# Taking the row maxima off inside ScalarE's exponential in the last three units of an attention kernel

**Profiler page.** The page is one execution under the profiler, slowest core; times in us unless marked ns, Lnnn a source line. Parts: engine busy times, 40 slices in busy tenths (PEclk is TensorE's granted clock), DMA queues, the critical chain, the costliest instruction groups (busy, mean ns, idle before and its releaser), DMA issues. The chain is left out here.

```text
span 110.5 us, 4021 instructions; the slowest of 8 cores (109.6 to 110.5 us)
## 1 busy us (share of the span) xinstructions
PE 99.9 (90%) x1416; PEld 81.2 (73%) x1416; DVE 103.8 (94%) x351; ACT 94.1 (85%) x257; POOL 86.4 (78%) x146
## 2 busy tenths in 40 slices
PE   5899799999899999999999999999999999996700
PEld 1337577887778797879798989797888897974600
DVE  5785989999999999999999999999999999999992
ACT  4655999999899899989898898998999887859950
POOL 6950399599999999999687999798999747569770
PEclk9999999999999999999999999999999999999996
DMA  3789100000000000000000000000000000000000
GB/s 84 90 183 328 34 0 6 3 9 0 3 0 6 0 0 6 0 6 0 0 9 3 0 6 0 0 6 0 0 6 0 9 0 3 9 0 0 0 0 0
DMA packets 1408, 2.23 MB, mean 20 GB/s; under 512 B 309, under 2 KB 1005, under 8 KB 1389
## 3 DMA queue, kind: packets, MB, share of 16 engines
q1 hardware_dynamic: 1309, 1.90, 7.2%
q10 hardware_dynamic: 80, 0.09, 0.2%
HBM read 1.99 MB, written 0.00 MB: 18 GB/s over the span
## 5 line engine op out<-in xcount | busy, mean ns | idle before, releaser
L384 POOL TENSOR_TENSOR probs<-expd,rsum_own 120x480 f32<-120x480 f32 (+1 forms) x36 | 32.5, 925 | 1.5 <-POOL rsum_own L372 0.2
L534 ACT ACTIVATE y_hi<-y_ps 128x480 f16<-128x480 f32 (+1 forms) x36 | 18.9, 538 | 4.9 <-PE s_ps L1198 2.3
L395 POOL TENSOR_TENSOR rstd<-var_eps,minus_half 120x4 f32<-120x4 f32 (+1 forms) x18 | 17.2, 958 | 6.4 <-ACT var_eps L594 6.2
L1198 PE MATMUL s_ps<-y_hi,q_hi 128*128 128x80 f16 x198 | 21.4, 205 | 0.8 <-DVE y_lo L789 0.8
L1198 PE MATMUL s_ps<-y_lo,q_hi 128*128 128x80 f16 x198 | 21.4, 205 | 0.0
L401 POOL TENSOR_SCALAR normed<-o_sb,neg_mean,rstd 120x128 f32<-120x128 f32 x44 | 19.3, 453 | 2.1 <-POOL rstd L395 2.1
L832 DVE TENSOR_TENSOR pt_lo<-pt_ps,pt_hi 120x480 f16<-120x480 f32 (+3 forms) x25 | 19.8, 806 | 0.3 <-ACT pt_hi L565 0.2
L1198 PEld LDWEIGHTS s_ps<-y_hi,q_hi 128*128 128x128 f16 x198 | 18.7, 102 | 1.8 <-ACT y_hi L534 1.2
L1198 PEld LDWEIGHTS s_ps<-y_lo,q_hi 128*128 128x128 f16 x198 | 18.6, 102 | 0.4 <-issue 0.2
L789 DVE TENSOR_TENSOR y_lo<-y_ps,y_hi 128x480 f16<-128x480 f32 (+1 forms) x32 | 18.2, 603 | 0.3 <-ACT y_hi L534 0.2
L565 ACT ACTIVATE pt_hi<-pt_ps 120x480 f16<-120x480 f32 (+1 forms) x36 | 17.8, 554 | 0.2 <-PE pt_ps L1210 0.2
(11 more groups left out here) (137 smaller groups left out, 300.5 us busy)
## 6 DMA issues: line engine op xcount, KB each, us to landing
w_in<-in_w SPq DMA_DIRECT2D x2, 256.0 KB, 6.8
x_t<-in_x SPq DMA_DIRECT2D x1, 420.0 KB, 7.4
x_t<-in_x SPq DMA_DIRECT2D x2, 120.0 KB, 4.8
x_t<-in_x SPq DMA_DIRECT2D x1, 240.0 KB, 6.4
read_out_in<-in_read_out SPq DMA_DIRECT2D x1, 180.5 KB, 7.5
w_qk_in<-in_w_qk SPq DMA_DIRECT2D x1, 128.0 KB, 2.5
w_vr_in<-in_w_vr SPq DMA_DIRECT2D x1, 128.0 KB, 5.7
x_t<-in_x ACTq DMA_DIRECT2D x1, 90.0 KB, 2.7
```

The lines of the kernel that those rows point to most:

```text
L384: pool.tensor_tensor(probs[:, half * TILES:half * TILES + nt, :, :], expd[:, k % 2, own, :].rearrange("p a (s f) -> p a s f", s=1).to_broa ...
L395: pool.tensor_tensor(rstd[:, k % NORM_BUFS, 0:nt], var_eps[:, k % 2, 0:nt], minus_half[:, 0:nt], ALU.pow).then_inc(rstd_done, 1)
L534: act.activation(y_hi[:, h, 0:cols], y_ps[:, h * 512:h * 512 + cols], ACT.Copy).then_inc(y_hi_copied, 1)
L1198: ins = pe.matmul(s_ps[:, t * H * F:(t + 1) * H * F], xs, y, start=(s == 0 and m == 0), stop=(s == SPT - 1 and m == len(parts) - 1))
```

**Old kernel.**

| what | value |
|---|---|
| time, median of 3 runs | 112.33 us (112.21 to 112.48) |
| profiled execution: its own time / span of the slowest core | 112.23 us / 110.5 us |
| busy over the span | PE 90%, DVE 94%, ACT 85%, POOL 78% |
| 86 to 90 us, busy of 4.00 | PE 4.00, DVE 4.00, ACT 3.64, POOL 1.94 |
| 90 to 94 us | PE 3.83, DVE 4.00, ACT 3.24, POOL 3.29 |
| 94 to 98 us | PE 3.94, DVE 4.00, ACT 3.13, POOL 2.88 |
| 98 to 102 us | PE 3.00, DVE 3.77, ACT 3.14, POOL 2.97 |
| 102 to 106 us | PE 2.37, DVE 3.90, ACT 3.47, POOL 2.92 |
| 106 to 110.5 us (of 4.50) | PE 0.21, DVE 2.25, ACT 1.14, POOL 1.47 |

**Reference program.**

```python
# for each of 3 layers; x is (512, 40, d_in), H = 2, no = 64
q, k, v = heads(Wq), heads(Wk), heads(Wv)
att = softmax(einsum('bhfd,bhgd->bhfg', q, k) / sqrt(no), axis=-1)
o = einsum('bhfg,bhgd->bhfd', att, v)
o = o.transpose(0, 2, 1, 3).reshape(Bx, Fx, H * no)
o = relu(o + einsum('bfi,oi->bfo', x, Wr))
x = (o - mean(o)) * rsqrt(var(o) + 1e-5) * lnw + lnb
# at the end
y = sigmoid(x.reshape(B, -1) @ Wf.T + bf)
```

**Modification.** In units 15, 16 and 17 VectorE's maxima are written negated to `neg_max`, and the shift is left out. ScalarE copies them, scaled, to `exp_bias`, and then makes one exponential for each tile and head (8, 8 and 6 of them, 120x40 each) straight from PSUM with that column as the bias. In these units TensorE's next scores wait for the exponentials instead of the shift. Counts of the semaphores are adapted, and the two `shift` calls of the end are gone.

```diff
...
+        neg_max = sb("neg_max", [P, TH])
+        exp_bias = sb("exp_bias", [P, 2, TH])
...
         def loaded_once(k):
 
             return k < 3
+
+        def by_bias(k):
+            return k >= UNITS - 3
+
+        def shifts_to(k):
+            return sum(not by_bias(n) for n in range(k + 1))
+
+        def biases_to(k):
+            return sum(by_bias(n) for n in range(k + 1))
 
         def at_once(k):
 
...
                 act.wait_ge(y_low_ready, sum(pe_subtracts(n) for n in range(k + 1)))
                 act.activation(y_lo[:, 0, 0:cols], y_ps[:, 0:cols], ACT.Copy).then_inc(y_lo_copied, 1)
 
+            def exp_by_bias(k):
+                th = tiles(k) * H
+                act.wait_ge(neg_max_done, biases_to(k))
+                act.activation(exp_bias[:, k % 2, 0:th], neg_max[:, 0:th], ACT.Copy, scale=S_SCALE).then_inc(exp_bias_done, 1)
+                for done in probs_done:
+                    act.wait_ge(done, k - 1)
+                act.wait_ge(exp_bias_done, biases_to(k))
+                for a in range(th):
+                    ins = act.activation(expd[:, k % 2, a, :], s_ps[0:P, a * F:(a + 1) * F], ACT.Exp, scale=S_SCALE,
+                                         bias=exp_bias[:, k % 2, a:a + 1])
+                ins.then_inc(exp_done, 1)
+
             def exp(k):
+                if by_bias(k):
+                    exp_by_bias(k)
+                    return
                 th = tiles(k) * H
-                act.wait_ge(shift_done, k + 1)
+                act.wait_ge(shift_done, shifts_to(k))
                 if exists(k - 2):
 
                     for done in probs_done:
...
                 th = tiles(k) * H
                 scores = s_ps[0:P, 0:th * F].rearrange("p (a f) -> p a f", f=F)
                 dve.wait_ge(scores_ready, k + 1)
-                dve.tensor_reduce(smax[:, 0:th], scores, AX.X, ALU.max).then_inc(max_done, 1)
+                if by_bias(k):
+                    dve.tensor_reduce(neg_max[:, 0:th], scores, AX.X, ALU.max, negate=True).then_inc(neg_max_done, 1)
+                else:
+                    dve.tensor_reduce(smax[:, 0:th], scores, AX.X, ALU.max).then_inc(max_done, 1)
 
             def shift(k):
                 th = tiles(k) * H
                 scores = s_ps[0:P, 0:th * F].rearrange("p (a f) -> p a f", f=F)
-                dve.wait_ge(max_done, k + 1)
+                dve.wait_ge(max_done, shifts_to(k))
                 dve.tensor_tensor(shifted[:, 0:th, :], scores,
                                   smax[:, 0:th].rearrange("p (a b) -> p a b", b=1).to_broadcast([P, th, F]),
                                   ALU.subtract).then_inc(shift_done, 1)
...
                 copy_v_lo(k - 2)
                 maxima(k)
                 moments(k - 3)
-                shift(k)
+                if not by_bias(k):
+                    shift(k)
                 copy_y_lo(k + 1, 0, 1)
                 copy_y_lo(k + 1, 1, 2)
                 sum_exps(k)
...
                 maxima(16)
                 centre_dots(12)
                 moments(13)
-                shift(16)
                 scale_dots(12)
                 copy_y_lo(17, 0, 1)
                 copy_y_lo(17, 1, 2)
...
                 statistics(14, 1)
                 maxima(17)
                 centre_dots(13)
-                shift(17)
                 moments(14)
                 sum_dots(14)
                 scale_dots(13)
...
                 pe.wait_ge(y_lo_copied, H * (k + 1))
                 pe.wait_ge(q_done, k + 1)
                 if exists(k - 1):
-                    pe.wait_ge(shift_done, k)
+                    if by_bias(k - 1):
+                        pe.wait_ge(exp_done, k)
+                    else:
+                        pe.wait_ge(shift_done, shifts_to(k - 1))
                 for t in range(tiles(k)):
                     for s in range(SPT):
                         n = t * SPT + s
...
```

More of the change, by code:

```diff
@@ L173, in build @@
         shift_done = sem("shift_done")
+        neg_max_done = sem("neg_max_done")
+        exp_bias_done = sem("exp_bias_done")
         exp_done = sem("exp_done")
```

**Effect.** The edit cost 2.9% of the run time.

The change made the kernel slower: 115.92 us (median of 6 runs, 114.9 to 116.12) against 112.42 us for the kernel before in the same runs (112.21 to 113.06). The ratio is 1.0286, with a 95% interval of 1.0241 to 1.033. By the ratio that is about 3.2 us, by the medians 3.5: some three times the 1.0 us of the forecast's sum, and the time lies above its range.

What follows compares the result with a forecast made beforehand. The prediction took VectorE to set the pace, with its sums waiting on a longer chain through ScalarE's exponentials. Losses of 0.45 + 0.55 + 0 = 1.0 us in units 15 to 17 gave 113.3 us, range 112.3 to 114.2.

Steps and rivals of the forecast that it cites:

- the forecast's sum: Loss added over units 15, 16 and 17: 0.45 + 0.55 + 0 = 1.0 us.
- the path through VectorE: Unit 15: VectorE must wait for the exponentials, its sum starting near 88.4 us instead of 87.92, 0.45 us late.
- The term that was mis-sized: ScalarE: small exponentials of 40 columns take 0.10 to 0.14 us each; unit 15 goes to about 88.4 us, not 87.55.
- The copy: ScalarE: the bias copy ahead of the small exponentials takes 0.20 us, as the small var_eps does.
- the one through TensorE: TensorE's value projection, at 88.19 us, waits for the rectified unit 13 and loses some 0.4 us too.
- The shift's gain: VectorE: three shifts give back about 1.1 us; in unit 15 it is free after y_lo some 0.4 us earlier.
- Unit 17, not neutral: Unit 17 was forecast nearly neutral, adding 0: ScalarE's idle 0.68 us for the shift pays for six small exponentials.
- the forecast's spacing: ScalarE: tiny operations follow one another after 0.09 us; 40-column exponentials should take 0.10 to 0.14 us each.
- full to the end: After unit 17 nothing has slack enough to give the loss back, as VectorE is full to the end.
- its other side: ScalarE's 0.7 us gaps absorb the small exponentials, most of 1.1 us is kept: 111.7 us; faster by over 0.2%: 0.12.

**Why the prediction was wrong in size.**

The forecast was 113.3 us with a range to 114.2, and slower with a chance of 0.80. The direction and the path through VectorE were right, the size was not: 115.92 us against 112.42 was measured. Of these 3.5 us, 2.87 lie in the stretch from the start of unit 14's exponential, the last one that is not changed, to the end of the kernel; this stretch took 27.39 us before and 30.26 after, and the forecast gave it 1.0 us more. Below, a train is the eight (in unit 17 six) small exponentials of a unit.

**The main cause.** Each small exponential takes its bias from a column in memory, and all of a train wait for a copy that prepares the columns. The column operand and this copy with its wait are the loss in the stretch. With the same exponentials at an immediate bias, the stretch from unit 14 to the end was 1.87 us shorter (113.58 us in all); with a ready column of zeros and no copy it was 0.95 us shorter (114.29 us); with both out it was 27.35 us, where the kernel before has 27.39 (112.40 us in all). 1.87 + 0.95 = 2.82 of 2.87 us. An exponential of 40 columns took 0.307 us with the operand and 0.207 with an immediate bias, and without the operand the three trains were 0.63, 0.70 and 0.53 us shorter, 1.86 us together.

**The term that was mis-sized.** The forecast said that 40 columns should hold ScalarE for 0.10 to 0.14 us each and that unit 15 would be done 1.3 us after the copy's start. The spacing was 0.18 us and the unit took 1.89. I worked it out from short and long operations that had no column operand, and the changed ones have one. With neither operand nor copy the train of eight took 0.86 us and its exponentials started 0.08 us apart. So the operand doubled what each held of the engine. With the copy it made VectorE's sums start late: by 1.10 us in unit 15, by 1.11 more in unit 16 and by 0.47 more in unit 17, where the forecast had 0.45, 0.55 and nothing; the end came another 0.19 later. The row of the very last exponential of the kernel before showed a hint:

```profile
103.09 0.20 ACT L594 ACTIVATE var_eps<-mean_var 120x4 f32<-120x4 f32 x1
...
108.18 0.27 ACT L741 ACTIVATE e_y<-s_ps,neg_bf 3x22 f32<-3x22 f32 x1 [1.19 <-PE s_ps L1348]
```

3x22 with a column as bias took 0.27 us, where a 4-column operation without one took 0.20. The Trainium skill, page "ScalarE: Activation LUTs", section "What ACT_TABLE_LOAD costs", gives an operation with immediate scale and bias 186 ns plus 0.833 ns a column, and 93 ns more for each pointer operand. By it I estimate 0.22 us and 0.31 us for 40 columns; the trace agrees, with 0.207 and 0.307; in the kernel with neither operand nor copy the middle one of unit 15 took 0.233.

**The copy.** The forecast put the copy that prepares the columns at 0.20 us, its duration. The first exponential starts 0.31 us after the copy's start, because it waits for the copy's end, whereas independent operations on this engine start about 0.1 us before the one ahead ends. Three of these are 0.93 us, and without the copies the stretch was 0.95 shorter.

**The path through VectorE, right; the one through TensorE, not.** The forecast had VectorE wait for the exponentials ahead of its sum, and it did: 1.23, 1.41 and 0.68 us of idle time on an engine that had been busy 4.00 of 4.00 us. With the rectifiers put ahead of the exponentials in units 15 and 16, TensorE's wait for them shrank from 2.8 to 0.9 us, but the sum of unit 15 and the end of the kernel both came 0.82 us later (116.51 us). TensorE got other waits in their place in that run, so it alone does not decide; the trace of the changed kernel does, for units 15 and 16. From its sum of unit 15 VectorE was busy without a gap up to the mean and variance that ScalarE stood waiting for ahead of unit 16's copy and train, 5.1 us as before the change, and TensorE was not on this way. So TensorE's wait of 0.96 us in unit 15, which the forecast had at 0.4 beside VectorE's, ran in parallel and was no second cost.

**The shift's gain, over-read by a little.** The forecast had VectorE free 0.4 us earlier in unit 15, at about 87.5 us. It was free 0.2 us earlier, at 87.79 on the old time line: the step after the shift, the low part `y_lo`, reads what ScalarE copies just then, and its second half started 0.03 us after the end of that copy. The shift gives its time back only up to the next wait.

**Unit 17, not neutral.** The forecast let ScalarE's idle 0.68 us pay for six exponentials. With the change in that unit alone the stretch grew by 0.34 us (112.65 us in all, a time that by itself cannot be told from the kernel before). The train took 1.22 us, not the 0.6 to 0.8 of the forecast's spacing, and what stood behind it on ScalarE, the copies of unit 16's probabilities, came late to VectorE. The forecast took VectorE as full to the end; it was not, and this row of the kernel before shows that it already waited for those copies:

```profile
100.53 1.16 DVE L832 TENSOR_TENSOR pt_lo<-pt_ps,pt_hi 120x960 f16<-120x960 f32 x1 [0.20 <-ACT pt_hi L565]
```

With the change in unit 17 that wait was 0.40 us.

**The way to a faster kernel.** The forecast gave its other side 111.7 us, with small exponentials 0.09 us apart that hide in ScalarE's gaps and most of the shifts' 1.1 us kept. The spacing exists without the operand (0.08 us), the gain does not: with neither operand nor copy the kernel took 112.40 us. With the copies kept and one bare exponential for each unit it took 112.16 us, and the stretch was 0.23 us shorter than before the change.

**What stays open.** The medians differ by 3.5 us and the traced stretch by 2.87. The remainder lies ahead of unit 14, where the program's work is the same; in the profiled executions the slowest core got its first input later. In the median of the executions the slowest core's span was 1.2 us above that of the middle core with the change (six executions), and 0.7 before (thirteen). Whether the change has a part in that was not tested, and so the two parts above account for the 2.87 us and not for the rest.

**What to carry to other kernels.**

- Before one wide ScalarE operation is split so that each piece can carry its own bias, price a piece by a row that has the same kinds of operands, not by size alone. Here a 40-column exponential held the engine 0.18 us with a column as bias and 0.08 without; with eight bare ones (0.86 us) in place of shift and wide exponential the kernel took as long as before, and with the operand (1.58 us) it did not.
- A small preparation step on the same engine, ahead of what another engine waits for, costs its whole duration plus the wait: 0.31 us here for a 0.20 us copy. With the column ready early the cost was gone; making it on another engine was not tried.
- Taking work off the fullest engine helps only if that engine's next input is not what the work was moved onto. Here VectorE gave away some 0.4 us a unit and then waited up to 1.41 us for the result.

**What the runs showed of the hardware that was not expected.**

- ScalarE's price for a column operand of the bias is the same for a fresh column for each tile and head (0.307 us) and for one constant column of zeros used throughout (0.316 us): it is paid on each instruction, not for new data.
- In a train of bare exponentials the starts lie 0.08 us apart while the durations in the records grow from 0.195 to 0.280 us. So the duration of one says little about what it holds of the engine; with the column operand they lie between 0.286 and 0.335 us, at 0.18 us from start to start.
- In this kernel's last three units delays of ScalarE arrived at the end one for one: 1.86 us of trains gave 1.87, and 0.93 us of copies gave 0.95.
- An exponential of 120x320 read straight from PSUM took 0.44 us, and from SBUF 0.46, so the source was not a part of the price that can be seen here.
